# Score matmuls in 32-row tiles over four banks, and masked keys written by ScalarE

**Trace summary.** The page is one execution under the profiler, slowest core; times in us unless marked ns, Lnnn a source line. Parts: engine busy times, 40 slices in busy tenths (PEclk is TensorE's granted clock), DMA queues, the critical chain, the costliest instruction groups (busy, mean ns, idle before and its releaser), DMA issues.

```text
span 695.8 us, 8997 instructions
## 1 busy us (share of the span) xinstructions
PE 565.9 (81%) x3668; PEld 332.2 (48%) x3668; DVE 387.2 (56%) x595; ACT 258.1 (37%) x380; POOL 157.7 (23%) x113
## 2 busy tenths in 40 slices
PE   6497759898999998968846687857686899999995
PEld 3165436775464644423212233423354467667664
DVE  6556126765444328696799998997665132311101
ACT  1053423554341332324423213525163547643231
POOL 3003200000000013263667535555021100010000
PEclk9888667997699999998978578997798799999998
DMA  5195010011000000042000010000100000000000
GB/s 183 33 384 213 5 25 3 2 62 61 1 1 0 1 0 1 0 158 85 0 0 0 0 33 0 1 0 3 45 2 1 4 13 1 1 1 16 1 1 16
DMA packets 7769, 23.63 MB, mean 34 GB/s; under 512 B 1456, under 2 KB 3120, under 8 KB 6960
## 3 DMA queue, kind: packets, MB, share of 16 engines
q1 hardware_dynamic: 7728, 23.06, 9.6%
HBM read 20.96 MB, written 0.52 MB: 31 GB/s over the span
## 4 chain that ended last, share of the span: by engine, by line
PE 56%; DVE 22%; ACT 6%; SPq 6%; issue 6%; POOL 3%; DMA 1%; DVEq 0%; ACTq 0%; POOLq 0%
PE banks L930 50%; DVE KMS L871 7%; SPq L275 6%; PE banks L958 4%; DVE MX L651 3%; DVE BIG L654 3%; DVE KMS L857 2%; DVE KMS L876 2%; ACT BIG L452 2%; PE banks L936 1%; ACT BIG L457 1%; POOL RS L374 1%; DVE ST L631 1%; DMA KMS<-KT 1%; ACT X L469 1%
## 5 line engine op out<-in xcount | busy, mean ns | idle before, releaser
L425 POOL TENSOR_TENSOR KMS<-V,BIG 128x1024 f32<-128x1024 f32 x32 | 87.7, 2746 | 93.2 <-ACT V L558 93.2
L930 PEld LDWEIGHTS banks<-moe,BIG 128*128 128x128 f32 x768 | 91.2, 194 | 18.6 <-issue 11.7
L374 POOL TENSOR_TENSOR RS<-VE,minus_half 128x4 f32<-128x4 f32 x16 | 18.2, 1137 | 359.7 <-DVE VE L641 359.7
L930 PE MATMUL banks<-moe,BIG 128*128 128x128 f32 x768 | 92.2, 277 | 2.9 <-DVE BIG L821 2.2
L930 PE MATMUL banks<-SPLITS,select_b 96*128 96x512 bf16 (+2 forms) x128 | 52.0, 426 | 51.7 <-DVE KMS L876 32.2
L651 DVE TENSOR_REDUCE MX<-banks 128x16 f32<-128x1024 f32 (+2 forms) x40 | 44.6, 1115 | 75.0 <-PE banks L930 75.0
L871 DVE TENSOR_TENSOR_SCAN KMS<-KMS 128x1024 f32<-128x1024 f32 x32 | 79.7, 2492 | 7.3 <-POOL KMS L425 7.2
L930 PE MATMUL banks<-KMS,second 128*128 128x512 f32 x128 | 79.0, 751 | 2.6 <-DVE KMS L876 2.6
L452 ACT ACTIVATE BIG<-BIG 128x1024 f32<-128x1024 f32 (+1 forms) x40 | 38.8, 972 | 80.2 <-DVE BIG L654 80.1
L930 PE MATMUL banks<-KMS,moe 128*128 128x512 f32 x128 | 63.6, 624 | 1.6 <-DVE KMS L919 1.6
L930 PEld LDWEIGHTS banks<-SPLITS,select_b 96*128 96x128 bf16 (+2 forms) x128 | 12.2, 101 | 105.3 <-DVE KMS L876 39.5
(11 more groups left out here) (156 smaller groups left out, 739.8 us busy)
## 6 DMA issues: line engine op xcount, KB each, us to landing
KMC<-in_ctx_keys_dram SPq DMA_DIRECT2D x2, 2048.0 KB, 12.9
moe<-in_w_dram SPq DMA_DIRECT2D x8, 512.0 KB, 13.5
KMC<-in_wide_keys_dram SPq DMA_DIRECT2D x2, 1024.0 KB, 4.8
moe<-in_w2b_dram SPq DMA_DIRECT2D x4, 512.0 KB, 8.2
KMS<-KT SPq DMA_DIRECT2D x96, 16.0 KB
V<-in_ones_at_dram SPq DMA_DIRECT2D x2, 576.0 KB, 7.6
V<-in_ctx_values_dram SPq DMA_DIRECT2D x2, 576.0 KB, 13.9
mid<-in_mid_dram SPq DMA_DIRECT2D x1, 1128.0 KB, 11.7
```

The lines of the kernel that those rows point to most:

```text
L374: nc.gpsimd.tensor_tensor(RS[s][:, :], VE[s][:, :], minus_half[:, :], ALU.pow).then_inc(sem["rstd_ready"][s], 1)
L425: nc.gpsimd.tensor_tensor(states(s, n), key_copies(s, n).unsqueeze(1).broadcast_to([P, 2, TOK]), XU[s], ALU.mult).then_inc(sem["drive_read ...
L930: return nc.tensor.matmul(out_, lhsT, rhs, start=start, stop=stop, skip_group_check=True)
```

**Old kernel.**

- Time, median of 3 runs: 697.69 us (694.21 to 698.05)
- The profiled execution: its own time: 697.61 us
- Its span in the profile: 695.8 us
- Busy: TensorE, VectorE, ScalarE, GpSimd: 565.9, 387.2, 258.1, 157.7 us
- Share of the chain that ended last: TensorE, VectorE: 56%, 22%
- Share of that chain in line 275, the DMA issues (SPq): 6%
- Maximum over scores (line 651), x40: 44.6 us busy, mean 1115 ns
- Subtraction of the maximum (line 654), x40: 44.7 us busy, mean 1117 ns
- Exponential (line 452), x40: 38.8 us busy, mean 972 ns
- Copy of transposed probabilities (line 457), x40: 36.9 us busy, mean 924 ns

**Reference program.**

```python
# 0 masked self attention, 16 heads of 8 features
scores = einsum('bhqd,bhkd->bhqk', q, k) / sqrt(8)         # q, k after rotary embedding
scores = where(causal, scores, -inf)
out = einsum('bhqk,bhkd->bhqd', softmax(scores), v) @ Wo.T + Wo_b
# 1 attention over 64 context keys and the 64 own keys, 16 heads of 8
k = concatenate([extra_k, k], axis=2); v = concatenate([extra_v, v], axis=2)
out = softmax(q * 8**-0.5 @ k.T) @ v @ w_proj.T + b_proj
# 2 mixture of 8 experts, the best 2 of each token
# 3 convolution, projections, and a recurrence over the tokens with 16 states
state = state * (1 - dtv * kk) + (x_t * dtv) * k_t;  y_t = sum_n state * q_t
# 4 attention over the context keys, 8 heads of 16, with a sequence mask
weights = softmax(Q @ K.T * 16**-0.5 + b[0] - 1e30 * (1 - mask))
# 5 norm, self attention with 16 heads of 8 (no mask), norm, 8 experts, the best 1
```

**Change tried.** Masked keys now have four slots for each of two sources: KM[:, 0] holds context keys, loaded ready-made (half as many bytes as before), and KM[:, 1] the stream's own. Slot j holds the features whose partition p has (p % 32) // 8 = j. ScalarE writes the four own slots, as a multiplication of all 128 partitions by a 0/1 column. The 96 DMA copies, the memsets of the key tensor and the waits for them are gone. Score matmuls take 32 partitions, so a group of four row strips writes the four banks of the stream, and a round (scores of two old units at once) begins when the heads of the round before are read. The wide attention with 8 heads does one round in full banks, where it had four units in half banks. The copies of queries and values out of PSUM go from ScalarE to VectorE in two stages. Two partition-moving copies of the recurrence's bf16 parts go from GpSimd to ScalarE. The padded convolution input and the wide keys have tensors of their own. The order strings of all engines are other ones.

```diff
-            def mask_keys(s, k):
-                sp.wait_ge(sem["k_ready"][s], k + 1)
-                for j in range(8):
-                    for c in range(2):
-                        p = c * 64 + j * 8
-                        load(KMS[s][p:p + 8, j, :], KT[s][p:p + 8, :], "own_loaded", s)
...
+                def mask_keys(source):
+                    for j in range(4):
+                        i = nc.scalar.activation(KM[s][:, 1, j, :], source, ACT.Identity, scale=mask4[:, j:j + 1])
+                    i.then_inc(sem["own_masked"][s], 1)
+                    yield True
...
-                act.wait_ge(sem["qk_psum"][s], 4)
-                nc.scalar.copy(QT[s][:, :], W[s][:, 3, :]).then_inc(sem["q_ready"][s], 1)
...
+                dve.wait_ge(sem["qk_psum"][s], 4)
+                nc.vector.tensor_copy(QT[s][:, :], W[s][:, 3, :]).then_inc(sem["q_ready"][s], 1)
...
-                nc.gpsimd.memset(KMS[s][:, :, :], 0.0).then_inc(sem["keys_cleared"][s], 1)
...
-                def attention(k0, units, width, keys, normed):
-                    yield from shift(k0, width, keys)
-                    yield from shift(k0 + 1, width, keys)
-                    for u in range(units):
-                        yield from normed(u)
-                        if u + 2 < units:
-                            yield from shift(k0 + u + 2, width, keys)
+                def attention(k0, scored, supers, keys, tiles, heads, width):
+                    for u in range(supers):
+                        yield from shift(k0 + 2 * u, scored + u + 1, keys)
+                        yield from shift(k0 + 2 * u + 1, scored + u + 1, keys)
+                        for c in range(2):
+                            yield from heads_normed(k0 + 2 * u + c, slice(u * tiles, u * tiles + tiles), heads, width)
...
-                def scores(k, tile, keys, width, opened=False):
-                    c = k % 2
-                    for b in range(2):
-                        for h in range(2):
-                            r = slice(h * 64, h * 64 + 64)
-                            t = (2 * tile + b) * 64
-                            i = mm(W[s][b * 64:b * 64 + 64, 2 * c + h, 0:width], QT[s][r, t:t + 64],
-                                   keys(r, t), start=not opened)
-                    i.then_inc(sem["scores_psum"][s], 1)
...
-                def attention(k0, units, tile, scored, blocks, n, values):
-                    yield from scored(0)
-                    yield from scored(1)
-                    for u in range(units):
-                        yield from transpose_probs(k0 + u, blocks)
-                        if 1 <= u < units - 1:
-                            pe.wait_ge(sem["heads_ready"][s], k0 + u)
-                            yield from scored(u + 1)
-                        yield from attend(k0 + u, blocks, tile(u), n, values(u))
+                def attention(k0, supers, tiles, scored, n, values):
+                    for u in range(supers):
+                        if u:
+                            pe.wait_ge(sem["heads_ready"][s], k0 + 2 * u)
+                        yield from scored(u)
+                        for c in range(2):
+                            yield from transpose_probs(k0 + 2 * u + c)
+                            yield from attend(k0 + 2 * u + c, tiles * u, n, values)
+
+                def own_scores(u, opened=False):
+                    for i in range(2):
+                        for b in range(2):
+                            t = (2 * (2 * u + i) + b) * 64
+                            for g in range(4):
+                                r = slice(32 * g, 32 * g + 32)
+                                j = mm(W[s][b * 64:b * 64 + 64, g, i * 256:i * 256 + 256], QT[s][r, t:t + 64],
+                                       KM[s][r, 1, :, t:t + 64], start=not opened)
+                    j.then_inc(sem["scores_psum"][s], 1)
...
-                    for b in range(2):
-                        for h in range(2):
-                            r = slice(h * 64, h * 64 + 64)
-                            t = (2 * (u // 2) + b) * 64
-                            bank = W[s][b * 64:b * 64 + 64, 2 * c + h, :].rearrange("p (j a k) -> p j a k", a=2, k=64)
-                            mm(bank[:, :, 0, :], QT[s][r, t:t + 64], KMC[s][r, slots, t:t + 64])
-                            i = mm(bank[:, :, 1, :], QT[s][r, t:t + 64], KMS[s][r, slots, t:t + 64])
-                    i.then_inc(sem["scores_psum"][s], 1)
...
+                    for a_ in range(2):
+                        for b in range(2):
+                            t = (2 * u + b) * 64
+                            for g in range(4):
+                                r = slice(32 * g, 32 * g + 32)
+                                bank = W[s][b * 64:b * 64 + 64, g, :].rearrange("p (j a k) -> p j a k", a=2, k=64)
+                                j = mm(bank[:, :, a_, :], QT[s][r, t:t + 64], KM[s][r, a_, :, t:t + 64])
+                    j.then_inc(sem["scores_psum"][s], 1)
```

More of the change, by code:

```diff
@@ L32 @@
[L32 to L40, removed]
@@ L142, in post_norm_decoder @@
         KT = two("KT", [P, TOK])
-        KMC = two("KMC", [P, 8, TOK])
-        KMS = two("KMS", [P, 8, TOK])
+        KM = two("KM", [P, 2, 4, TOK])
+        KMF = [t.rearrange("p a j t -> p (a j) t") for t in KM]
+        WK = two("WK", [P, 2, TOK])
+        PADX = two("PADX", [P, BATCHES, 68])
         V1 = two("V1", [P, BATCHES, NH, 9])
@@ L165, in post_norm_decoder @@
         MIDB = [t[0:32, 2, :] for t in SPLITS]
+        LOWB = [t[0:32, 3, :] for t in SPLITS]
         GT = [t[0:24, 0, :] for t in SPLITS]
@@ L449, in steps, with softmax @@
             def steps(s):
[L450 to L458, removed]
+                def softmax(k0, n, scale):
+                    for k in range(k0, k0 + n):
+                        c = k % 2
+                        act.wait_ge(sem["scores_shifted"][s], k + 1)
+                        nc.scalar.activation(probs(s, c), probs(s, c), ACT.Exp, scale=scale
+                                             ).then_inc(sem["probs_ready"][s], 1)
+                        yield True
+                        act.wait_ge(sem["probsT_psum"][s], k + 1)
+                        nc.scalar.copy(probs_t(s, c), W[s][:, 2 * c:2 * c + 2, :].rearrange("p a b -> p (a b)")
+                                       ).then_inc(sem["probsT_ready"][s], 1)
+                        yield True
+                def mask_keys(source):
+                    for j in range(4):
+                        i = nc.scalar.activation(KM[s][:, 1, j, :], source, ACT.Identity, scale=mask4[:, j:j + 1])
+                    i.then_inc(sem["own_masked"][s], 1)
                     yield True
@@ L481, in x_transposed @@
                     yield True
-                for k in range(4):
-                    yield from softmax(k, 512, 8 ** -0.5)
+                act.wait_ge(sem["first_loaded"], 32)
+                act.wait_ge(sem["k_ready"][s], 1)
+                yield from mask_keys(KT[s][:, :])
+                yield from softmax(0, 4, 8 ** -0.5)
                 yield from heads_transposed(0)
@@ L489, in steps @@
                 act.wait_ge(sem["qk_psum"][s], 3)
-                nc.scalar.copy(KT[s][:, :], W[s][:, 0, :]).then_inc(sem["k_ready"][s], 1)
-                yield True
-                act.wait_ge(sem["qk_psum"][s], 4)
-                nc.scalar.copy(QT[s][:, :], W[s][:, 3, :]).then_inc(sem["q_ready"][s], 1)
[L494 to L503, removed]
+                yield from mask_keys(W[s][:, 0, :])
+                yield from softmax(4, 8, 8 ** -0.5)
                 yield from heads_transposed(1)
@@ L545, in steps, with place_parts @@
                 yield True
+                def place_parts(k, parts):
+                    act.wait_ge(sem["parts_split"][s], k + 1)
+                    nc.scalar.copy(parts[32:64, :], MIDB[s])
+                    nc.scalar.copy(parts[64:96, :], LOWB[s]).then_inc(sem["parts_placed"][s], 1)
+                    yield True
+                yield from place_parts(0, SPK[s])
+                yield from place_parts(1, SPL[s])
                 def one_minus(n):
@@ L568, in steps @@
                 yield True
-                for k in range(12, 16):
-                    yield from softmax(k, 256, 0.25)
+                yield from softmax(12, 2, 0.25)
                 yield from normalize(4, X)
@@ L658, in shift, with heads_normed @@
                     yield True
-                def heads_normed(k, tile, heads, width, some=None):
+                def heads_normed(k, tiles, heads, width):
                     c = k % 2
+                    n = tiles.stop - tiles.start
                     dve.wait_ge(sem["heads_psum"][s], k + 1)
-                    o = W[s][:, 2 * c, 0:heads * (width + 1)].rearrange("p (h d) -> p h d", d=width + 1)
-                    step(nc.vector.reciprocal(RC[s][:, c, 0:heads].unsqueeze(2), o[:, :, width:width + 1]))
```

(89 more changed lines are left out.)

194 lines of the change are left out of this document (77 added, 117 removed).

**Estimate beforehand.** Bounds: waits for key copies at the start of each masked attention, and TensorE, the busiest engine, in the cross attention. 697.7 - 22 (copies) - 16 (of 25 on scores) = about 660 us, range 638 to 684 us.

**Outcome.** Run time went down by 4.6%.

The changed kernel takes 665.33 us (median of 4 runs, 661.32 to 666.96) against 697.26 us before (median of 4): a ratio of 0.9544, 95% interval 0.9499 to 0.9589, so 31.9 us less. The profiled execution after took 661.3 us, the fastest of its four; its span is 659.5 us. The one before took 697.6 us, span 695.8 us. So some 4 us of the difference between the two profiles are scatter.

The account below looks back on a forecast made before the run.

Parts of the forecast that it names:

- the rest of the change: Cross attention: score matmuls 25 us shorter on TensorE, of which 16 us counted because VectorE limits and scores aren't computed ahead.
- the first term: Start of each masked attention: key copies go, four ScalarE writes (2.4 us a stage) replace them; 22 us gained.
- The recurrence: The recurrence, like the expert stages, was to stay unchanged and only start earlier; no gain counted.
- The score matmuls: Scores on TensorE, 51.9 us: eight 32x64 tiles at once instead of four 64x64 nearly halve it, 25 us less.
- The step that failed: Cross attention: other TensorE work keeps its column counts, VectorE needs near 50 us, so 71 us shrinks to about 60.
- The way to the other side: Attention: 18 serial rounds, unfilled by the other stream, lose 3 us each, 54 us; about 714 us; chance of slower 0.06.

Follow-up runs that it names:

- the second kernel with copies: The changed kernel with the own keys' DMA copies and memsets put back, and four extra bf16 matmuls in each cross attention round's pause: 683.95 us.

**Why the prediction was right in its time and wrong in two of its terms.**

**The time.** 660 us was forecast, within 638 to 684; 665.3 was measured. That it came so close is luck. The sum took 22 us off for the copies and 16 us for the rest of the change, the shorter score matmuls above all. Putting the copies alone back costs 45.6 us, so the first term was 23.6 us too small, and what is left for the rest of the change, 31.9 - 45.6, is not a gain of 16 us but a loss of 13.7. The two errors nearly cancel.

**The main cause is that the DMA copies of the own keys are gone.** With the copies, and the memsets that they need, put back into the changed kernel alone, it takes 710.9 us: they cost 45.6 us. The prediction counted 22 us: the parts of the chain that ran through the copies, less ScalarE's writes, less a third that the other stream's work would take back. But the waits stood in front of both streams in turn: TensorE waited for copies five times, 31.3 us in all. And what it did around these waits ran slower: TensorE was busy 16.7 us longer with the same matmuls, most of that in the own attention, where its granted clock was 0.67 instead of 0.89 (0.73 in the second kernel with copies; 0.86, 0.87 and 0.79 in the three others without). By stages, in the profile with the copies back, the first cross scores come 28.7 us later, the cross attention is 11.0 us longer, the recurrence 8.9 us and the last attention 8.3 us. These and a rest of 0.8 us make 57.7 us, because that execution was 8 us over its median and the changed kernel's 4 us under its own.

**The recurrence** was said to be "unchanged, only earlier". It took 187.3 us instead of 198.6. Why stays open. The copies hardly touch it: in the profile with the copies back the stretch runs from 314 to 510 us, and those of the last attention are issued from 507 and from 573 us. One memset of 1.8 us lies in it (the recurrence uses the key tensor as scratch, so it is zeroed again for the last attention). And it was also 5.8 us and 6.6 us longer than in the changed kernel in two variants without any copies (filler matmuls ahead of the scores, and ScalarE's writes doubled).

**That gain needs the rest of the change.** The kernel before with ScalarE masks alone takes 685.1 us, only 10.5 us less. Its 64-row tiles need eight slots, so eight writes a stage. Doubling the four writes of the changed kernel costs 10.9 us (676.2 us). The copies also had less to give there: TensorE waited 18.1 us for them in the kernel before. The rest of the shortfall, some 24 us of the 45.6, lies in the old order strings, the units over two banks, or both; that was not separated.

**The score matmuls.** That their time would nearly halve, by 25 us, was right: 51.9 to 26.8 us. How many tiles work at once can be estimated from the columns that pass in a microsecond at full clock. Eight records of 128x512, which fill the array, start 3.54 us before what follows them, 1,160 columns in a microsecond. In the kernel before eight score records of 64x256 take 0.48 us, 4,270 columns, 3.7 times as many; in the changed kernel 32 records of 32x256 take 1.05 us, 7,800 columns, 6.7 times as many:

```profile
595.38 3.70 PE L912 MATMUL banks<-KM,moe 128*128 128x512 f32 x8
598.92 1.28 PE L912 MATMUL banks<-moe,BIG 128*128 128x128 f32 x10
```

```profile
127.32 0.68 PE L930 MATMUL banks<-KMC,QT 64*64 64x256 f32 x8
127.80 0.63 PE L930 MATMUL banks<-KMS,QT 64*64 64x256 f32 x8
```

```profile
74.76 1.12 PE L912 MATMUL banks<-KM,QT 32*64 32x256 f32 x32
75.81 1.09 PE L927 MATMUL banks<-second,BIG 128*128 128x128 f32 x8
```

So nearly four tiles of 64 rows, and six to seven of 32 rows, run at once. The Trainium skill ("TensorE: Matmul & The Clock Gate", section "Why this matters for your kernels") states that small matmuls in distinct row groups of the array run at the same time; the trace agrees with these numbers.

**The step that failed** is the next one: that the cross attention would shrink from 71 to about 60 us, with VectorE as the limit, because the other TensorE work kept its column counts. Measured from its first scores to the first expert matmul, it grew from 74.3 to 93.4 us. Some 9 us of that are no loss but matmuls that the new order moved into this stretch (an estimate from the busy times of the 68 more records in it). The rest is that column counts stayed, but time per column did not: TensorE's granted clock in the stage fell from 0.82 on average to 0.62, and stood at 0.50 (1.2 GHz) from about 97 to 141 us. The transposes of the probabilities went from 43.9 to 51.5 us and the cross attention's products with the values from 19.8 to 26.9 us. That took back 14.7 of the 25 us on TensorE, and a round became 10.5 us long with TensorE, not VectorE (5.4 us busy in it), as its limit.

**That this was the clock was shown; the pause in each round is only part of what held it down.** In the steady state TensorE waits 1.10 us once a round for ScalarE's copy of the transposed probabilities, and from 97 to 141 us the clock does not rise. With four extra bf16 matmuls in that pause the granted clock is 0.94, the round 6.6 us, the stage 69.5 us, and the kernel takes 640.9 us. So the clock cost about 24 us, nearly as much as the tiles gained on TensorE. With the same four matmuls ahead of the scores, where they fill no pause, the clock is 0.81 on average and unsteady, and the kernel takes 662.8 us. There the matmuls also lengthen each round by themselves, 7 to 10 us in the stage, which came out 6.2 us shorter all the same. By this estimate more than half of what the clock could give came from the added work wherever it stood, and the remainder from closing the pause. The Trainium skill says in "TensorE: Matmul & The Clock Gate", section "What's actually happening", that "the default state is throttled, and activity releases the throttle"; the rise from 0.62 to 0.94 with more work agrees with that. A pause of 1.10 us alone does not hold the clock down: with the filler ahead of the scores it was 0.99 from 91 to 102 us with that pause in every round. The kernel before started the stage at 0.50 too, from 94 to 113 us, and then ran at 0.98 to 152 us, with pauses of up to 1.54 us. Why it rose there and not in the changed kernel was not tested; its scores used more rows and took longer.

**The way to the other side.** The prediction feared that a stream that holds all four banks can't compute scores ahead, that 18 rounds lose 3 us each, and that the time ends at 714 us. The loss was smaller. With the pauses filled, TensorE is busy in 62.0 of 69.5 us of the stage; 8.9 us of that are the added matmuls, so the eight rounds leave 16.4 us without work of their own, 2 us each, and the kernel before left 11.2 us in the same stage. The new tiles and order did make the kernel slower as long as the copies stayed (710.9 us against 695.7 in the same comparison). With the pauses filled as well it takes 684.0 us, so the low clock, not the lost lookahead, is enough to explain that loss.

**Not predicted and not settled.** From the first expert matmul to the first sum of the recurrence 8.6 us went (123.9 to 115.3). The copies are no part of it, since with them back it is 115.3 too. Much of it is work moved ahead: 424 TensorE records stand there instead of 486, and 44 of those that left, 5.1 us in the kernel before, are the end of one stream's cross attention. Together the two stretches from the first cross scores to the first sum of the recurrence grew from 198.2 to 208.7 us.

**What to carry to other kernels.**

Putting a wait for small DMA copies in front of TensorE can cost twice: here TensorE stood idle for 31.3 us, and was busy 16.7 us longer with the same matmuls at a lower granted clock. What it is worth to take such copies away depends on the kernel around them (10.5 us in one, 45.6 us in the other), so try it in both. When matmuls are made shorter, read the granted clock of that stage in the new profile before believing the busy times: TensorE can be 90% busy, with one short pause in each round, and still run at half its clock. Then cheap matmuls in the pause may pay (24 us here), and the same matmuls beside it may not (nothing here, although they raised the clock). When stretches of two kernels are compared, count the instructions in each first: a new order moves work across the cuts.

**What the runs showed of the hardware that was not expected.**

- A stretch of 44 us with TensorE 90% busy (39.6 of 44.0 us), in rounds of 9.4 us of work and one pause of 1.10 us, ran at a granted clock of 0.51. The same rounds with four added matmuls, and pauses of about 0.24 us twice in a round, ran at 1.00 (91 to 124 us).
- Rounds that kept the pause of 1.10 us ran at both levels: 0.99 from 91 to 102 us and 0.55 from 135 to 146 us in the kernel with the added matmuls ahead of the scores.
- The same 32 filler matmuls gave a mean clock of 0.94 in the stage when they stood in the pause, and 0.81 next to other work.
- The own attention ran at 0.67 and 0.73 in the two kernels with waits for copies and 32-row tiles, at 0.86 to 0.89 in three without the copies, and at 0.79 in the fourth, with ScalarE's writes doubled. TensorE was busy for 50.1 us at 0.67 and for 37.8 us at 0.89 with the same matmuls.
- Small SBUF-to-SBUF copies left the sync queue about 0.67 us apart, and the last took 1.98 us to land, so from the first issue of 16 of them to the reader 12.1 us passed. Eight ScalarE writes of 128x512 stood on the chain with 4.74 us.
